# A depthwise 3x3 sign convolution after group norm: units of 56 columns with all 256 channels in place of 112 columns with 128

**Trace summary.** How to read it: one execution, slowest core, us unless ns; L and a number is a source line. 1 busy time by engine, 2 the same in 40 slices (tenths; PEclk the granted TensorE clock), 3 DMA queues, 4 the chain that set the end, 5 groups by cost and what they waited for, 6 DMA issues and landing times.

```text
span 1434.1 us, 32447 instructions
## 1 busy us (share of the span) xinstructions
PE 817.3 (57%) x12800; PEld 781.5 (54%) x12800; DVE 866.2 (60%) x1062; ACT 530.2 (37%) x1281; POOL 4.2 (0%) x18
## 2 busy tenths in 40 slices
PE   0857554567544576555775446764547755557751
PEld 0856554566544566544665436664546654456651
DVE  6867555667545676455975446764556654567652
ACT  0524432334433344333344223443333442334440
POOL 1000000000000000000000000000000000000000
PEclk9987777887777887777887778876778777788776
DMA  9899999999999999999999999999999999999996
GB/s 229 193 297 301 314 298 294 310 295 303 297 294 291 294 294 298 296 295 299 290 292 284 294 281 313 301 302 277 302 297 280 296 300 298 302 296 306 299 275 180
DMA packets 819816, 414.30 MB, mean 289 GB/s; under 512 B 16524, under 2 KB 819340, under 8 KB 819676
## 3 DMA queue, kind: packets, MB, share of 16 engines
q1 hardware_dynamic: 819676, 412.14, 102.4%
HBM read 206.55 MB, written 205.52 MB: 287 GB/s over the span
## 4 chain that ended last, share of the span: by engine, by line
SPq 86%; DVE 4%; issue 4%; PE 2%; DMA 1%; ACT 1%; DVEq 0%; ACTq 0%
SPq L101 49%; SPq L105 37%; PE conv L223 2%; DVE slots L282 2%; DMA slots<-x_dram 1%; DVE signs L271 1%; DVE bands L264 1%; ACT unread L177 1%; SPq L131 1%; PE averages L203 0%; DVE bands L240 0%; DVEq L42 0%; ACT stats L169 0%; DVEq L306 0%; ACTq L176 0%
## 5 line engine op out<-in xcount | busy, mean ns | idle before, releaser
L223 PE MATMUL conv<-signs,bands 112*128 112x112 fp8e4 x12288 | 768.2, 224 | 39.3 <-DVE signs L271 10.8
L223 PEld LDWEIGHTS conv<-signs,bands 112*128 112x128 fp8e4 x12288 | 721.5, 103 | 67.2 <-issue 55.0
L177 ACT ACTIVATE unread<-slots 112x896 uint8<-112x896 f32 x512 | 481.7, 942 | 600.3 <-DMA slots<-x_dram 600.3
L271 DVE TENSOR_SCALAR signs<-slots,stats 112x896 fp8e4<-112x896 f32 x512 | 348.0, 685 | 466.0 <-ACT stats L169 466.0
L282 DVE TENSOR_TENSOR slots<-slots,conv 112x896 f32<-112x896 f32 x512 | 550.9, 1087 | 63.0 <-PE conv L223 62.6
L203 PE MATMUL averages<-stats,averager 112*112 112x2 f32 x512 | 96.9, 259 | 549.2 <-ACT unread L177 549.2
L203 PEld LDWEIGHTS averages<-stats,averager 112*112 112x112 f32 x512 | 85.0, 213 | 556.9 <-ACT unread L177 520.6
L169 ACT COPY stats<-averages 112x2 f32<-112x2 f32 x256 | 41.0, 160 | 268.5 <-PE averages L203 268.5
L177 ACT ACTIVATION_READ_ACCUMULATOR unread<-slots 112x1 f32 x512 | 95.8, 187 | 0.0
L264 DVE TENSOR_TENSOR bands<-mask,pattern 112x672 uint32<-112x672 uint32 x32 | 26.1, 855 | 0.0
L243 DVE TENSOR_SCALAR bands<-bands 112x6144 f32<-112x6144 f32 x1 | 3.4, 3360 | 10.4 <-DMA bands<-kern_dram 10.4
(11 more groups left out here) (5 smaller groups left out, 0.5 us busy)
## 6 DMA issues: line engine op xcount, KB each, us to landing
slots<-x_dram SPq DMA_DIRECT2D x512, 392.0 KB, 6.0
out_dram<-slots SPq DMA_DIRECT2D x512, 392.0 KB, 5.7
bands<-kern_dram SPq DMA_DIRECT2D x6, 126.0 KB
bands<-kern_dram SPq DMA_DIRECT2D x2, 84.0 KB
bands<-kern_dram SPq DMA_DIRECT2D x2, 42.0 KB
```

What stands on the lines that cost most here:

```text
L177: nc.scalar.activation(unread[:, g % 2, :, :], slots[:, slot, :, g * GC:(g + 1) * GC], ACT.Copy, accum_out=stats[:, slot, g:g + 1]).then_i ...
L223: product = nc.tensor.matmul(sums_to[:, c, 0:W], bands[:, at:at + FULL], signs[:, g % SIGN_BUFS, c // QC, dw:dw + W, c % QC], start=dw == ...
L271: nc.vector.tensor_scalar(signs[:, g % SIGN_BUFS, :, 1:W + 1, :], slots[:, slot, :, g * GC:(g + 1) * GC].rearrange("p w (q c) -> p q w c", ...
```

**Timings so far.**

| what | before |
|---|---|
| median of 3 runs | 1434.3 us (1429.14 to 1442.98) |
| profiled execution, its own time | 1435.78 us |
| its span in the trace | 1434.1 us |
| mean granted TensorE clock | 0.783 |
| VectorE busy | 866.2 us (60%) |
| TensorE matmul busy | 817.3 us (57%) |
| ScalarE busy | 530.2 us (37%) |
| GpSimd busy | 4.2 us (0%) |
| moved by DMA | 414.30 MB, mean 289 GB/s |
| chain that ended last | sync queue (SPq) 86%, VectorE 4%, issue 4%, TensorE 2% |

**Computes.**

```python
def ste_sign(x):
    return jnp.where(x >= 0, 1, -1)            # as float32

def _gn(v, G=32, eps=1e-5):                    # 8 channels to a group
    B_, H_, W_, C_ = v.shape
    g = v.reshape(B_, H_, W_, G, C_ // G)
    m = jnp.mean(g, axis=(1, 2, 4), keepdims=True)
    s = jnp.var(g, axis=(1, 2, 4), keepdims=True)
    return ((g - m) / jnp.sqrt(s + eps)).reshape(v.shape)

# x: (16, 112, 112, 256) float32, kernel: (3, 3, 256, 1) float32
xq = ste_sign(_gn(x))                          # only the sign of x - mean matters
rhs = ste_sign(kernel).reshape(3, 3, 1, 256)
out = x + conv(xq, rhs, SAME, feature_group_count=256)   # depthwise
```

**Change tried.** A unit is now one image's left or right side: 56 columns with all 256 channels. The units run left, right of image 0, then of image 1, and so on, through three slots of 57 columns; the extra column holds a copy of the neighbouring side's edge column, which two small ScalarE copies write once both sides are in. The loads and stores go in 8 pieces of 7 columns, each over all 256 channels, so a row of a piece is 7,168 contiguous bytes in DRAM in place of 7 runs of 512 bytes. The sums of both sides make an image's means, so the right side's sums of an image precede its first sign.

SBUF holds the bands of 128 channels, so GpSimd builds the other half over them twice in each image (32 builds an image, 528 in all, an int32 product of a pattern and a mask), each two groups released by the convolution that last read the bands they replace. A step is now two groups (16 channels) of 56 columns: 48 products of 55 or 56 columns, two sign instructions and one add. The loads read the image's 112 rows (`LOAD_ROWS = H`).

```diff
--- before.py
+++ after.py
...
-HC = C // HALVES
-GROUPS = HC // GC
-UNITS = HALVES * IMAGES
+GROUPS = C // GC
+HALF_GROUPS = GROUPS // HALVES
+SIDES = 2
+SW = W // SIDES
 SLOTS = 3
-CHUNKS = 16
...
+PIECES = 8
+CW = SW // PIECES
+STORE_LEAD = 3
 PAIR = 2
 PAIRS = GROUPS // PAIR
+HALF_PAIRS = PAIRS // HALVES
+PC = PAIR * GC
+STEPS = SIDES * PAIRS
+SUMS = SIDES * GROUPS
 LEAD = 2
-SIGN_BUFS = 4
+SIGN_BUFS = 3
+SIGN_BYTES = PC * (SW + 1)
 CONV_BUFS = 3
 MATS = TAPS * GC
 FULL = 128
 GROUP_BYTES = MATS * H + FULL - H
 PERIOD = 8
+ROUND = 3
 def conv_preact(nc: bass.Bass, x: bass.AP, kern: bass.AP, out: bass.AP):
     kern_rows = kern.rearrange("a b c m -> a (b c m)")
+    x_rows = x.rearrange("b h w c -> (b h) w c")
+    out_rows = out.rearrange("b h w c -> (b h) w c")
     TC = TAPS * C
+    LOAD_ROWS = H
     with ExitStack() as ctx:
         def sb(name, shape, dt):
@@ -46,31 +56,39 @@
         def sem(name):
             return ctx.enter_context(nc.semaphore(name))
-        slots = sb("slots", [H, SLOTS, W, HC], F32)
...
+        slots = sb("slots", [FULL, SLOTS, SW + 1, C], F32)
+        bands = sb("bands", [H, HALF_GROUPS * GROUP_BYTES], FP8)
+        pattern = sb("pattern", [H, GROUPS, MATS, PERIOD], FP8)
+        signs = sb("signs", [H, SIGN_BUFS, SIGN_BYTES], FP8)
+        sums = sb("sums", [H, SIDES, GROUPS], F32)
+        unread = sb("unread", [H, SW, GC], U8)
+        averager = sb("averager", [H, 1], F32)
...
+        def slot_of(image, side):
+            return (SIDES * image + side) % SLOTS
+        def columns(side):
+            return slice(side, side + SW)
+        def step_of(s):
+            side, t = s // PAIRS, s % PAIRS
+            return side, (t + HALF_PAIRS * side) % PAIRS
+        def step_signs(s):
+            return signs[:, s % SIGN_BUFS, :].rearrange("p (q w c) -> p q w c", q=PC // QC, c=QC)
         block = ctx.enter_context(nc.Block())
-        def dram_chunk(t, u, j):
...
         @block.sync
         def _(sp):
-            def load(u, slot, j):
...
+            def piece(side, k):
+                return (slice(side + k * CW, side + (k + 1) * CW),
+                        slice(side * SW + k * CW, side * SW + (k + 1) * CW))
+            def load(i, side, k):
+                rows = LOAD_ROWS if i < IMAGES - 1 else H
+                cols, at = piece(side, k)
+                landed = (left_loaded[i % ROUND] if side == 0 else edge_loaded if k == 0 else right_loaded)
+                sp.dma_start(slots[0:rows, slot_of(i, side), cols, :],
+                             x_rows[i * H:i * H + rows, at, :]).then_inc(landed, 16)
+            def store(i, side, k):
+                cols, at = piece(side, k)
+                sp.dma_start(out_rows[i * H:(i + 1) * H, at, :],
+                             slots[0:H, slot_of(i, side), cols, :]).then_inc(stored[side][k], 16)
+            def turn(i, side, ahead):
+                sp.wait_ge(added, STEPS * i + PAIRS * (side + 1))
+                for k in range(PIECES + STORE_LEAD):
+                    if k < PIECES:
+                        store(i, side, k)
+                    n = k - STORE_LEAD
+                    if n >= 0 and ahead < IMAGES:
+                        sp.wait_ge(stored[side][n], 16 * (i + 1))
+                        if side == 0 and n + 1 < PIECES:
+                            sp.wait_ge(stored[side][n + 1], 16 * (i + 1))
+                        load(ahead, 1 - side, n)
+            load(0, 0, 0)
             sp.wait_ge(taps_cleared, 2)
             for r in range(PERIOD):
                 rows = taps[r:H:PERIOD, :, :]
...
+            for i, side in ((0, 0), (0, 1), (1, 0)):
+                for k in range(1 if (i, side) == (0, 0) else 0, PIECES):
+                    load(i, side, k)
+            for i in range(IMAGES):
+                turn(i, 0, i + 1)
+                turn(i, 1, i + 2)
...
+            def build(g):
+                dst = band_ints[:, g % HALF_GROUPS, 0:MATS * H // 4].rearrange(
+                    "p (m a b) -> p m a b", m=MATS, b=PW)
+                src = pattern_ints[:, g, :].rearrange("p (m b) -> p m b", b=PW)
+                src = src.unsqueeze(2).to_broadcast([H, MATS, H // PERIOD, PW])
+                msk = word_mask[:, :].rearrange("p (a b) -> p a b", b=PW)
+                msk = msk.unsqueeze(1).to_broadcast([H, MATS, H // PERIOD, PW])
+                nc.gpsimd.tensor_tensor(dst, src, msk, ALU.mult).then_inc(bands_ready, 1)
+            def image(i):
+                for side in range(SIDES):
+                    for t in range(HALF_PAIRS):
+                        pool.wait_ge(conv_ready, i * STEPS + side * PAIRS + t + 1)
+                        for k in range(PAIR):
+                            build((1 - side) * HALF_GROUPS + t * PAIR + k)
+            for g in range(HALF_GROUPS):
+                build(g)
+            image(0)
+            with pool.Fori(0, (IMAGES - 1) // ROUND) as r:
+                for j in range(ROUND):
+                    image(r * ROUND + j + 1)
         @block.scalar
         def _(act):
-            def pair_means(u, slot, q):
...
+            def side_sums(i, j, side, after_first):
+                def save_means(q):
+                    act.wait_ge(averages_ready, i * PAIRS + q + 1)
+                    nc.scalar.copy(means[:, q * PAIR:(q + 1) * PAIR],
+                                   averages[:, 0:PAIR]
+                                   ).then_inc(means_ready, 1)
                 for g in range(GROUPS):
-                    if after_first or g >= 2:
...
+                    n = side * GROUPS + g
+                    if after_first or n >= 2:
+                        act.wait_ge(sums_ready, i * SUMS + n - 1)
+                    unused = unread[:, :, :] if g % 2 else unread_too[:, 0:SW * GC].rearrange(
+                        "p (w c) -> p w c", c=GC)
+                    nc.scalar.activation(unused,
+                                         slots[0:H, slot_of(j, side), columns(side),
+                                               g * GC:(g + 1) * GC],
+                                         ACT.Copy, accum_out=sums[:, side, g:g + 1]
+                                         ).then_inc(sums_ready, 1)
+                    if side == 1 and g % PAIR == PAIR - 1:
+                        q = g // PAIR
+                        if q == 0:
+                            save_means(0)
+                        elif q > 1:
+                            save_means(q - 1)
+                if side == 1:
+                    save_means(PAIRS - 1)
+            def image(i, j, round_, after_first=True):
+                act.wait_ge(left_loaded[j], 16 * PIECES * (round_ + 1))
+                side_sums(i, j, 0, after_first)
+                act.wait_ge(edge_loaded, 16 * (i + 1))
+                left, right = slot_of(j, 0), slot_of(j, 1)
+                nc.scalar.copy(slots[0:H, right, 0, :], slots[0:H, left, SW - 1, :])
+                nc.scalar.copy(slots[0:H, left, SW, :], slots[0:H, right, 1, :]
+                               ).then_inc(edges_saved, 1)
+                act.wait_ge(right_loaded, 16 * (PIECES - 1) * (i + 1))
+                if after_first:
+                    act.wait_ge(signs_ready, i * STEPS)
+                side_sums(i, j, 1, after_first)
+            image(0, 0, 0, after_first=False)
+            with act.Fori(0, (IMAGES - 1) // ROUND) as r:
+                for j in range(ROUND):
+                    image(r * ROUND + j + 1, (j + 1) % ROUND, r + (j + 1) // ROUND)
         @block.tensor
         def _(pe):
             pe.wait_ge(averager_ready, 1)
-            pe.wait_ge(borders_ready, SIGN_BUFS)
             pe.wait_ge(pads_ready, 1)
-            def pair_averages(u, slot, q):
...
+            def pair_averages(i, q, after_first):
+                pe.wait_ge(sums_ready, i * SUMS + GROUPS + PAIR * (q + 1))
+                if q or after_first:
+                    pe.wait_ge(means_ready, i * PAIRS + q)
+                for side in range(SIDES):
+                    average = nc.tensor.matmul(averages[:, 0:PAIR],
+                                               averager[:, :].to_broadcast([H, H]),
+                                               sums[:, side, q * PAIR:(q + 1) * PAIR],
+                                               start=side == 0, stop=side == SIDES - 1)
+                average.then_inc(averages_ready, 1)
+            def channel(sums_to, moving, g, c, side):
+                for dw in (1, 0, 2):
+                    at = g * GROUP_BYTES + (dw * GC + c) * H
+                    lo = max(0, 1 - dw - side)
+                    hi = min(SW, SW + 2 - dw - side)
+                    off = dw - 1 + side
+                    product = nc.tensor.matmul(sums_to[:, lo:hi], bands[:, at:at + FULL],
+                                               moving[:, lo + off:hi + off],
+                                               start=dw == 1, stop=dw == 2)
+                return product
+            def step(i, s, after_first):
```

(148 more changed lines are left out.)

77 lines of the change are left out of this document (25 added, 52 removed).

**Outcome.** The kernel now needs 13.6% more time.

The changed kernel takes 1631.7 us (median of 4 runs, 1620.18 to 1633.69) against 1433.2 us before; the ratio is 1.136, 95% interval 1.128 to 1.144. It is 14% slower, where 1275 us was forecast. The profiled execution took 1630.95 us, its span is 1629.2 us. Runs over 1.5% above the fastest of their kernel are left out of every time and ratio here; that concerns only the last experiment, where six of ten runs took 1420.4 to 1431.5 us and four 1393.4 to 1412.6 (the median of all ten is 1421.2, ratio to before 0.987).

What follows compares the result with a forecast made beforehand. It took the kernel as bound by its transfers. First image 37, taps 5, left sides 16 x 39 = 624, exchanges 15 x 37 = 555, last right side 34 and last store 20 summed to 1275 us, between 1170 and 1410.

Steps and rivals of the forecast that it cites:

- that structure: Image order: an image costs the left side's work plus one exchange, the right side's work hiding under the exchange.
- Its 39: Left side of an image: about 5 us until the first signs, then 16 steps, given as 39 us.
- The step that failed: Left side's step: one add, 1.09 us, and two half-length signs, 0.4 us each, about 1.95 us.
- its row for TensorE: TensorE's products: 24 with 112 columns and as many weight loads took 1.3 us, so 48 take 1.3 to 2.6.
- VectorE's own term: VectorE in a step: one add of 1.09 us and two signs of 0.4 us each, about 1.95 us.
- The exchange: Between left sides: storing one 6.42 MB unit and loading another, 12.85/345 = 37 us, 44 at 289 GB/s.
- The rate: Transfers with long packets: 345 GB/s, a guess 10% above the best slice of 314.
- The start: Before the first left side: first image in 37 us, taps 5 us.
- The strongest way to slower: GpSimd's builds: at 2.8 us or more, 16 outlast each side, 32 x 45 us, time about 1500 us.

Runs made afterwards that it cites:

- the last experiment: The changed kernel with means from the left side alone, no rebuilds in the images and one average for each image; 1409.3 us, ratio to before 0.978.

**Why the prediction was wrong.**

It forecast 1275 us, between 1170 and 1410, and gave slower a chance of 0.15; the kernel takes 1631.7 us. The main cause is that each image costs its left side's work and then an exchange (storing one unit of 6.42 MB and loading another), one after the other, 50.8 + 46.8 = 97.7 us, where the kernel before kept its transfers going all the time and needed 90 us. The prediction had that structure and mis-sized both terms, at 39 + 37 = 76 us. It counts the few us before the first sign with the left side, the measured split counts them with the exchange; the sum is the same. Its 39 doesn't come out of its own terms either: 5 us and 16 steps of 1.95 are 36.2.

**The structure was right.** "One image costs the left side's work plus one such exchange" is what the trace shows: in the image shown the DMA engines run at 54 GB/s for 22 us, until the left side's last add frees its slot. The packets' own time fell from 1469 to 1263 us, and about 367 us in which the engines have no packets outweigh that. When an image's means were taken from its left side alone, so that the next left side needn't wait for its right side's loads, the time fell by 80 us to 1551.7 us, 57 of them in the images. It didn't fall further, since the work of the two sides, 51.2 and 39.4 us, is then what an image costs.

**The left side was taken as 39 us and takes 50.8.** This is the largest error, 16 x 11.8 = 189 us. The step that failed is that a step costs what VectorE needs, 1.95 us, with TensorE somewhere between 1.3 and 2.6 us beside it, and nothing for the averages. TensorE sets it, at 2.97 us: 48 products take 2.26 us, since the engine runs at 1.2 GHz (granted clock 0.52 over the left side), and the averages between them, now four passes to a pair of groups for two sides, take 0.70. With the averages of all but one pair taken out, the second half of the left side shown ran at a clock of 0.78 with a median step of 1.73 us, and the kernel took 1533.8 us, 98 us less. Of the 1.24 us that the step lost there, 0.70 are the averages themselves; the rest came with the higher clock, up to VectorE's own pace. That the clock stays low is owed to the averages too: taking them out raised its mean over the left sides from 0.51 to 0.66 with the rebuilds in place, and from 0.51 to 0.77 without them. Why they have that effect is open, since the kernel before had averages of two passes between its products, and its clock rose about 5 us after a unit's first products, as their pace shows:

```profile
550.46 4.64 PE L223 MATMUL conv<-signs,bands 112*128 112x112 fp8e4 x48
...
555.24 2.92 PE L223 MATMUL conv<-signs,bands 112*128 112x112 fp8e4 x48
```

The prediction took its row for TensorE from a stretch at that higher pace. VectorE's own term was too low as well, in half of the steps: with signs that overlap a build it needs 2.9 us and not 1.95, which is hidden as long as TensorE takes 2.97.

**The exchange was taken as 37 us and takes 46.8**, another 15 x 9.8 = 147 us. The rate was a guess, 345 GB/s. In the exchange shown the engines move 312 GB/s, of which about 1 MB in 13.9 are already stores of the next exchange, so its own 12.85 MB take 44.8 us: 287 GB/s, what the kernel before had with its short packets. Another 2.6 us lie between the last load and the first sign (547.6 to 550.2). A part of the slow rate lies in the 112 rows: with loads of 128 rows the packets took 82 us less of the engines although 27.5 MB more were moved, the exchange fell to 44.2 us, and the time by 60 us to 1572.1 us. Why the remainder doesn't reach the 380 to 397 GB/s that the other exchange of an image shows was not tried.

**The start was taken as 42 us and took 57.8**, 16 us more: the first two units must be in before the first sign and came at about 250 GB/s, 51 us for 12.85 MB in place of 37. With the means taken from the left side alone the first sign came at 43.3 us.

**The strongest way to slower named the wrong engine.** It was that GpSimd's builds, at 2.8 us or more, would outlast a side. A build takes 1.44 us, below the 1.7 that were estimated. It does hold up VectorE: two signs take 0.82 us alone and 1.97 to 2.05 while builds run, 310 us of VectorE's busy time in all. But leaving all 512 rebuilds out of the images gave 1616.3 us, 1% less: on the left side TensorE is slower anyway, and on the right side the exchange lasts longer. They cost more once the averages are gone: with the averages of all but one pair left out, leaving out the rebuilds as well brought 1533.8 us down to 1480.3.

**What would have made it faster** took three things at once, and each leaves out work that the result needs: no rebuilds, one average for each image, and means from the left side alone gave 1409.3 us, 0.978 of the kernel before. None of them alone came nearer than 6.5% above it (1616.3, 1533.8 and 1551.7 us). The released order with one average but with the rebuilds was not run, so whether all three are needed is open.

**What to carry to other kernels.**

When a buffer is freed only by the last step of a stage, and the next stage needs all of what is then loaded, add the stage and the transfer rather than take the longer of the two, and ask how long the transfer engines will be idle. Price each stage of the sum at the clock it will run at: here 48 products took 2.26 us at 1.2 GHz and 1.31 at full clock, and a row read at full clock priced the wrong one. Put the small work between the large in the sum too: the averages took 0.70 us of a step of 2.97 and kept the clock low besides. An engine that is slowed by another (here VectorE by GpSimd) costs next to nothing while a third engine is as slow, so a large gain in busy time is not yet a gain in time: 310 us of busy time were worth 15 us.

**What the hardware showed that was not expected.**

- GpSimd's int32 products hold up VectorE's signs: two signs took 0.82 us alone and about 2.0 us during builds, while VectorE's adds, which read one operand from PSUM, stayed at 1.07 to 1.09. The builds lost little by it, 1.44 us each against 1.33 at the start. The Trainium skill, GPSIMD Engine Reference, section Specifications, says that GpSimd shares its SBUF interfaces with VectorE and names contention with VectorE instructions in a 2-port mode or with two SBUF inputs. The adds, with one input in SBUF, aren't named there and weren't slowed, so for them the trace agrees; that the signs run in such a mode no record here shows.
- In the packet records of the two traces the median packet of 512 bytes took 27 ns and that of 7,168 bytes 272 ns, 19 and 26 bytes a nanosecond. But the means are 29.0 and 350 ns, 17.7 and 20.5 bytes a nanosecond, so long packets were worth 16% a byte here, and 32% with loads of 128 rows. The Trainium skill, DMA: Bandwidth & Descriptors, section Specifications, calls 512 bytes the smallest transfer for line rate; by this measurement packets of 512 bytes fall short of the rate of longer ones, and the measurement decides.
- Of the packets of 7,168 bytes 27% took over 400 ns with 112-row loads and 9% with 128-row loads; their mean fell from 350 to 307 ns.
- TensorE reached a product of 56 columns each 27 ns with a new 128-column weight load for each: at a granted clock of 1.00 three adds in a row stood 1.31 us apart, waiting for 48 products each.

```profile
535.95 1.09 DVE L387 TENSOR_TENSOR slots<-slots,conv 112x896 f32<-112x896 f32 x1 [0.63 <-PE conv L302]
537.27 1.09 DVE L387 TENSOR_TENSOR slots<-slots,conv 112x896 f32<-112x896 f32 x1 [0.23 <-PE conv L302]
538.58 1.09 DVE L387 TENSOR_TENSOR slots<-slots,conv 112x896 f32<-112x896 f32 x1 [0.23 <-PE conv L302]
```
